# A tokenizer, attention and expert block on one core: a new order of the work at four places

## The chip, the cores and the metric

The kernel runs on one core of a Trainium2 chip. The time is the device time of one execution in microseconds (us); of several executions the median is given. A core has five engines with a queue of instructions each, worked off in order: PE (TensorE, matrix products; it also transposes by a product with the unit matrix), DVE (VectorE), ACT (ScalarE), POOL (GpSimd) and SP (SyncE, here only for DMAs). They wait for each other by semaphores. POOL also issues the indirect DMAs, those whose rows go to addresses that were computed.

## The reference

32 images of 3x64x64 become 16 tokens each, 32 texts have 128 tokens of 192 numbers. Cut to what matters:

```python
xs = concatenate([x] + [shift(x, s) for s in four_shifts])   # 15 channels
t  = patches of 16x16 of xs, 3840 numbers each
h  = layernorm(t) * gamma + beta @ W + b                     # 32 x 16 x 192
h  = concatenate([h, txt], axis=1)                           # 32 x 144 x 192
h  = h + attention(layernorm(h))                             # 12 heads of 64, causal, softmax
x  = layernorm(h)
p, e = top_k(softmax(x @ Wr), 2); p = p / p.sum()            # 8 experts
pos  = how many earlier (token, choice) chose the same expert
keep = pos < 864                                             # 1.5 * 4608 / 8
h  = h + sum over the two choices of p * keep * (gelu(x @ w1[e] + b1[e]) @ w2[e] + b2[e])
```

## The kernel before, in words

Products that need more than half precision are made from split numbers: a 16-bit high part, written by ACT, and the 16-bit rest, written by DVE or POOL ("low"), so one product is three to five matmuls.

**Tokenizer.** 128 partitions hold 32 images x 4 rows of patches; the four patches of such a row are the windows 0 to 3. For each window DVE makes statistics (`stats`), POOL the power of -1/2 (`scale`, two operations), ACT writes the normalized window twice (`window`: `nx` in 32 bits, `nxh` in 16), POOL subtracts them (`nxl`, L345). PE transposes `nxh` and `nxl`, ACT and DVE copy the transposes out of PSUM (`evac_t`), PE multiplies (`products`), DVE adds the bias (`him`). Beside it SP loads the weights of the attention in four lots into two places of `stage`; ACT (`split_hi`) and DVE (`split_lo`) split them, and a place is loaded again once both are done. After the last window POOL builds the masks. Then all engines meet (a barrier), `himg_d` holds the image tokens.

**Pairs.** 18 pairs of 2x128 tokens: pairs 0 and 1 are the image tokens of 16 images each, pairs 2 to 17 two texts each, which also see the keys and values of their images. They run in a software pipeline of steps: in step `s` each engine works off a list, written out by hand, of calls `f(off, ...)`, where `off` says that the call belongs to pair `s - off`; a pair that doesn't exist is left out. For one pair:
- step -1: layernorm (`stats`, `aggr`, `var_x` on DVE, `inv_x` on POOL, `norm_x`, `high_x`, `low_x`), `transpose_x`
- step 0: ten projections `item(0, n)`, n < 6 for queries and keys, then values; ACT writes the high part (`high`), DVE the low part (`low`, semaphore `pjl`). Two PSUM banks `pj` take turns.
- step 1 (and a part of step 2): four rounds `scores(1, d)`, each with two units u = 2d, 2d + 1 of three heads: `rowmax` on DVE, `exps` and `cast` on ACT, `low_p` on POOL, `transpose_p` on PE, `evac` on DVE, `pv` on PE; after two units `inv`, `norm` (DVE), `high_a` (ACT), `low_a` (POOL). The next scores need the banks `sps` that `exps` reads.
- step 2: `transpose_a`, `evac_a` and the output product `merge` (18 matmuls for each half), `residual`, layernorm (`stats2`, `aggr2`, `var_h`, `inv_h`)
- step 3: `norm_h`, `high_r`, `low_r`, `transpose_r`, `router`, top two experts, `count` (how many before chose the same)
- step 4: slots in the buffer `xg_d` of the experts' rows (`pick`, `slot`, `address`, `send_to`), then four indirect DMAs on POOL (`send`), which scatter the two halves of the pair to the slots of their two choices.

The list ends with step 22, so pair 17 has five steps in which ever fewer calls are left. An image's rows get their slots only when the texts of all earlier images are counted. `place_images(v, ch, 0, 3)` computes them for three of four tiles of image rows at the end of step 18, POOL scatters these six times at the end of step 19, and the fourth tile comes after the steps. The chain of small DVE operations waits at each link for the one before (`ch.here`, `ch.after`).

`init_pool` clears `v16`, `vi`, `pi` and `tb` on POOL ahead of step -1, and raises `init`, which SP awaits at step 0 and the others at step 1.

**Experts.** For each expert 864 rows in 7 blocks of 128 (the last of 96). Step t makes the first product of expert t and the second of expert t - 1. The first is 12 parts q, each of 128 hidden numbers (m) by one half of the rows (hf): five matmuls, ACT's gelu, ACT's copy `h` in 16 bits, DVE's rest (`hld`). After some q, by the table `F2AT`, PE makes one block of the second product (19 matmuls); DVE weights it (`y2`), POOL adds it to the output by an indirect DMA. The first add of an expert waits until all of the expert before have landed. Beside it the next expert's rows are loaded and transposed, its weights loaded and split.

## Time and profile before

| what | us |
| --- | --- |
| median of 3 runs | 845.35 |
| the runs | 844.38 to 846.76 |
| the profiled execution | 847.61 |
| its span, first to last instruction | 845.70 |
| PE busy | 735.6 |
| DVE busy | 639.2 |
| ACT busy | 590.9 |
| POOL busy | 514.5 |

The profile is of one execution. The span is what the rows cover; 1.91 us of the execution lie outside it. Busy times of matmuls are modelled ends of pipelined work. PEld is the load of PE's weights. The granted clock is the share of 2.4 GHz that TensorE got, so 0.5 is 1.2 GHz. Rows give the line of the kernel, the operation, what it writes and reads, and in brackets the idle time before it and what ended that.

### The profile page before, as it was taken

How to read it: one execution, taken by the hardware profiler on the slowest of the kernel's cores; microseconds unless marked ns; L12 is line 12 of the kernel's file. 1: busy time of each engine (PE TensorE's matmuls, PEld its weight loads, DVE VectorE, ACT ScalarE, POOL GpSimd, SP SyncE). 2: the span in 40 equal slices, each digit the busy share in tenths (PEclk: the TensorE clock that was granted, in tenths of full speed). 3: DMA queues.
4: the chain of work that ended last, by engine and by line, in shares of the span. 5: the costliest groups of instructions: out<-in, count | busy, mean ns of one | idle time of the engine just before them, and what ended most of it. 6: DMA issues, size and time to landing. Idle time of an engine off the chain costs nothing.

```text
span 845.7 us, 25377 instructions
## 1 busy us (share of the span) xinstructions
PE 735.6 (87%) x9539; PEld 612.3 (72%) x9539; DVE 639.2 (76%) x1830; ACT 590.9 (70%) x1383; POOL 514.5 (61%) x612
## 2 busy tenths in 40 slices
PE   3689389999999999999999999986407999999994
PEld 3689257888788888888888888865303677777774
DVE  7892368889999999999999999878253666666651
ACT  1775168888788888888888888874135776676660
POOL 7666425565577877778777787676460244445555
PEclk9899699999999999999999999989556999999998
DMA  9961113111111212112121131400105655665223
GB/s 282 253 152 29 47 58 100 36 39 28 24 45 49 55 30 55 49 49 55 31 55 49 50 90 41 122 27 15 34 8 166 161 116 125 148 144 92 30 28 40
DMA packets 97034, 63.60 MB, mean 75 GB/s; under 512 B 48046, under 2 KB 91547, under 8 KB 96656
## 3 DMA queue, kind: packets, MB, share of 16 engines
q1 hardware_dynamic: 85648, 51.24, 23.2%
q0 software_dynamic: 11264, 10.74, 7.7%
q8 instruction: 76, 1.25, 0.6%
q14 instruction: 46, 0.38, 0.2%
HBM read 39.60 MB, written 24.15 MB: 75 GB/s over the span
## 4 chain that ended last, share of the span: by engine, by line
PE 61%; DVE 8%; ACT 7%; issue 7%; POOL 4%; DMA 1%; POOLq 0%; ACTq 0%; SPq 0%; DVEq 0%
PE pj L679 9%; PE pj L1732 7%; PE po L794 6%; PE pj L685 6%; PE po L1747 5%; PE sps L717 4%; PE ptp L1747 4%; PE ops L1732 3%; PE po L783 2%; DVE xn L1037 2%; PE ptp L736 2%; PE ops L758 2%; PE ptp L737 2%; ACT p L1364 2%; PE sps L724 2%
## 5 line engine op out<-in xcount | busy, mean ns | idle before, releaser
L1837 POOL DMA_INDIRECT out<-y,tok x56 | 91.7, 1637 | 116.1 <-DVE y L1804 105.7
L1527 POOL TENSOR_TENSOR pl<-p,ph 128x384 f16<-128x384 f32 x144 | 131.8, 917 | 41.0 <-ACT ph L1382 38.5
L1364 ACT ACTIVATE p<-sps,nm 128x144 f32<-128x144 f32 (+1 forms) x432 | 128.8, 390 | 9.9 <-DVE nm L900 8.9
L679 PE MATMUL pj<-xt,wqkvh 128*128 128x256 f16 x648 | 107.3, 275 | 3.8 <-ACT xt L1418 1.5
L1815 DVE TENSOR_TENSOR h<-g,h 128x432 f16<-128x432 f32 x96 | 58.3, 607 | 68.7 <-ACT h L1766 68.6
L1576 POOL DMA_INDIRECT xg_d<-rows,sli x64 | 66.4, 1037 | 45.0 <-DVE sli L1227 35.8
L910 DVE COPY pt<-ptp 128x896 f16<-128x896 f16 (+1 forms) x144 | 86.1, 608 | 4.1 <-PE ptp L740 2.2
L938 DVE SCALAR_TENSOR_TENSOR qk<-pj,qk 128x512 f16<-128x512 f32 x108 | 73.6, 681 | 16.0 <-ACT qk L1347 15.0
L900 DVE TENSOR_REDUCE nm<-sps 128x3 f32<-128x432 f32 (+1 forms) x144 | 81.9, 590 | 4.9 <-PE sps L724 4.4
L1382 ACT ACTIVATE ph<-p 128x384 f16<-128x384 f32 x144 | 74.3, 537 | 15.3 <-PE ptp L740 13.9
L679 PE MATMUL pj<-xt,wqkvl 128*128 128x256 f16 x432 | 83.0, 274 | 0.0
L1536 POOL TENSOR_TENSOR a<-a 128x384 f16<-128x384 f32 x72 | 65.6, 911 | 21.1 <-ACT a L1392 20.1
L1347 ACT ACTIVATE qk<-pj 128x512 f16<-128x512 f32 x108 | 66.8, 618 | 13.5 <-PE pj L679 13.5
L679 PEld LDWEIGHTS pj<-xt,wqkvh 128*128 128x128 f16 x648 | 58.6, 98 | 17.1 <-ACT xt L1418 7.3
L1761 ACT ACTIVATE g<-pj,b1t 128x432 f32<-128x432 f32 x64 | 39.2, 613 | 41.2 <-PE pj L1732 41.2
L736 PE MATMUL ptp<-ident,ph 128*128 128x128 f16 x432 | 63.0, 220 | 0.9 <-POOL pl L1527 0.8
L794 PE MATMUL po<-woh,at 128*128 128x192 f16 x432 | 62.0, 253 | 1.3 <-DVE at L993 1.3
L737 PE MATMUL ptp<-ident,pl 128*128 128x128 f16 x432 | 62.9, 220 | 0.0
L1766 ACT ACTIVATE h<-g 128x432 f16<-128x432 f32 x96 | 54.0, 563 | 3.4
L765 PE MATMUL ops<-v,pt 128*128 128x65 f16 x432 | 54.5, 194 | 0.0
L764 PE MATMUL ops<-v,pt 128*128 128x65 f16 x432 | 54.5, 193 | 0.0
L794 PE MATMUL po<-wol,at 128*128 128x192 f16 x216 | 54.4, 252 | 0.0
(251 smaller groups left out, 2397.3 us busy)
## 6 DMA issues: line engine op xcount, KB each, us to landing
stage<-in_L_ffn_w SPq DMA_DIRECT2D x16, 384.0 KB, 6.2
xg_d<-zbuf SPq DMA_DIRECT2D x8, 588.0 KB, 5.5
xg<-xg_d SPq DMA_DIRECT2D x8, 588.0 KB, 4.6
stage<-in_L_ffn_w SPq DMA_DIRECT2D x8, 576.0 KB, 5.9
out<-h SPq DMA_DIRECT2D x36, 96.0 KB
vi<-vimg_d SPq DMA_DIRECT2D x192, 16.2 KB
hin<-in_txt SPq DMA_DIRECT2D x16, 192.0 KB, 2.8
hres<-in_txt SPq DMA_DIRECT2D x16, 192.0 KB, 3.1
```

Source lines behind the costliest of these rows:

```text
L679: mm = pe.matmul(bank[:, t * 256:(t + 1) * 256], (wqkvh, wqkvl)[w][:, b, c:c + P], xt[:, q, e, :], start=i == 0, stop=i == 4)
L736: pe.transpose(bank[:, r * P:(r + 1) * P], ph[:, u % 2, r, :], ident[:, :])
L737: mm = pe.transpose(bank[:, (3 + r) * P:(4 + r) * P], pl[:, u % 2, r, :], ident[:, :])
L794: mm = pe.matmul(po[:, j * D:(j + 1) * D], at[:, j, z, c, :], w[:, c, :], start=n == 0, stop=n == 17)
L900: v.tensor_reduce(nm[:, u % 2, :], sps[u % 2][:, 0:3 * SEQ].rearrange("p (r c) -> p r c", r=3)[:, :, lo:SEQ], X, ALU.max, negate=True).the ...
L910: v.tensor_copy(pt[:, u % 2, 0:n, :], ptp[u % 2][:, 0:n * P].rearrange("p (n c) -> p n c", n=n)).then_inc(S["ptv"], 1)
L1364: i = a.activation(p32[:, u % 2, r, lo:SEQ], sps[u % 2][:, r * SEQ + lo:(r + 1) * SEQ], ACT.Exp, bias=nm[:, u % 2, r:r + 1])
L1382: a.activation(ph[:, u % 2, :, :], p32[:, u % 2, :, IT:SEQ], ACT.Copy).then_inc(S["phd"], 1)
L1527: g.tensor_tensor(pl[:, u % 2, :, :], p32[:, u % 2, :, IT:SEQ], ph[:, u % 2, :, :], ALU.subtract).then_inc(S["pll"], 1)
L1732: mm = pe.matmul(f1b[q % 3][:, 0:HALF], (w1h, w1l)[w][:, par, b, m * P:(m + 1) * P], xgt[:, par, e, hf * HALF:(hf + 1) * HALF], start=n == ...
L1747: mm = pe.matmul(f2b[u % 2][0:BLK[u], 0:D], h16[:, pr, z, c, u * P:u * P + BLK[u]], w[:, pr, c, :], start=False, stop=n == 17)
L1837: g.indirect_dma_start(out, bass.IndirectOffsetOnAxis(ap=tok[0:n, 1 - par, u, :], axis=0), y2[0:n, 1 - par, u, :], None, compute_op=ALU.ad ...
```

## The change

Seven things change. In the tokenizer, `scale(1)` goes ahead of the loop, `window` writes `nxh` first and `nx` after it, `split_lo` of lot n follows one window later, and the last two lots are split after the loop. POOL runs step -1 ahead of `init_pool`. `scores` and `pv` wait for the projections that they read rather than for all. The image rows of tile t get their slots by `place_img(off, k)`, seven pieces (k = 0 to 6) strewn over DVE's list, five steps after the pair that completes the count (pairs 5, 9, 13, 17), and are scattered one step later. Steps 17 to 22 become one list, for all engines but SP. The first product takes the first half of the rows for all m, and then the second half. The second product of expert t does its blocks 0 to 2 in step t, and 3 to 6 in step t + 1.

The lists of steps before 17 are those of before, moved into `if s < TAIL`, with the `place_img(5, k)` and `send_img(6, kk)` that are shown.

```diff
+TAIL = 17
...
                 weights(1)
+                scale(1)
                 for w in range(4):
...
-                    if w < 3:
+                    if 0 < w < 3:
                         scale(w + 1)
...
-                    a.activation(nx[:, :, :, :], shifted, ACT.Identity, bias=enm[:, w:w + 1], scale=ers[:, w:w + 1]).then_inc(e_nx, 1)
                     if w >= 2:
                         a.wait_ge(e_tp, 8 * (w - 1))
+                        a.wait_ge(e_lo, w - 1)
                     a.activation(nxh[:, w % 2].rearrange("p s (r c) -> p s r c", c=16), shifted, ACT.Identity,
                                  bias=enm[:, w:w + 1], scale=ers[:, w:w + 1]).then_inc(e_hi, 1)
+                    if w:
+                        a.wait_ge(e_lo, w)
+                    a.activation(nx[:, :, :, :], shifted, ACT.Identity, bias=enm[:, w:w + 1], scale=ers[:, w:w + 1]).then_inc(e_nx, 1)
...
                     evac_t(a, w, 1, 0)
+                    if w < 2:
+                        split_hi(a, w, *SPLITS[w])
+                for w in range(2, 4):
                     split_hi(a, w, *SPLITS[w])
...
-                    split_lo(v, w, *SPLITS[w])
+                    if 0 < w < 3:
+                        split_lo(v, w - 1, *SPLITS[w - 1])
                 out_of_psum(3)
+                split_lo(v, 3, *SPLITS[3])
...
+                if d < 2:
+                    wait(pe, "pjl", 10 * p + 3 * (d + 1))
                 if d == 0:
-                    wait(pe, "pjl", 10 * p + 6)
...
+                if u % 2 == 0:
+                    wait(pe, "pjl", 10 * p + 7 + u // 2)
                 if u == 0:
-                    wait(pe, "pjl", 10 * p + 10)
...
+            else:
+                scores(1, 0); transpose_a(2, 0, 0); transpose_p(2, 6); pv(2, 5); item(0, 0); transpose_p(2, 7); transpose_a(2, 0, 1); pv(2, 6)
+                scores(1, 1); pv(2, 7); transpose_r(3); transpose_p(1, 0); item(0, 1); transpose_p(1, 1); pv(1, 0); scores(1, 2)
+                router(3); item(0, 2); transpose_p(1, 2); transpose_a(2, 1, 0); pv(1, 1); transpose_p(1, 3); item(0, 3); scores(1, 3)
+                transpose_a(2, 1, 1); pv(1, 2); pv(1, 3); merge(2, 0); merge(2, 1); transpose_p(1, 4); item(0, 4); transpose_p(1, 5)
+                scores(0, 0); item(0, 5); count(3); pv(1, 4); transpose_p(1, 6); transpose_a(1, 0, 0); item(0, 6); pv(1, 5)
+                transpose_p(1, 7); scores(0, 1); transpose_a(1, 0, 1); pv(1, 6); pv(1, 7); item(0, 7); transpose_r(2); transpose_p(0, 0)
+                transpose_p(0, 1); item(0, 8); router(2); pv(0, 0); scores(0, 2); transpose_a(1, 1, 0); pv(0, 1); item(0, 9)
+                transpose_a(1, 1, 1); transpose_p(0, 2); merge(1, 0); scores(0, 3); merge(1, 1); pv(0, 2); transpose_p(0, 3); transpose_p(0, 4)
+                count(2); pv(0, 3); transpose_p(0, 5); pv(0, 4); transpose_a(0, 0, 0); transpose_p(0, 6); pv(0, 5); transpose_a(0, 0, 1)
+                transpose_p(0, 7); pv(0, 6); transpose_r(1); pv(0, 7); router(1); transpose_a(0, 1, 0); transpose_a(0, 1, 1); merge(0, 0)
+                merge(0, 1); count(1); transpose_r(0); router(0); count(0)
...
                 if isb(p):
+                    ch.after(v, "tid")
                     ch.done(v.tensor_copy(r_[:, :, TC], tid[:, :]), "row")
...
+            def place_img(off, k):
+                p = s - off
+                if not live(p) or image_after(p) is None:
+                    return
+                a = image_after(p)
+                t = slice(a, a + 1)
+                if k == 0:
+                    wait(v, "cpd", p + 1)
+                    if a == 0:
+                        ch.done(v.tensor_tensor(ppi[:, :], seli[:, :], iota8[:, :], ALU.mult), "pi")
+                        ch.after(v, "pi")
+                        ch.done(v.tensor_reduce(pki[:, 0:1], ppi[:, :], X, ALU.add), "pi")
+                        ch.after(v, "pi")
+                        ch.done(v.scalar_tensor_tensor(tidi[:, :], pki[:, 0:1].broadcast_to((P, 4)), float(SEQ - IT), ppos[:, :], ALU.mult,
+                                                       ALU.add), "pi")
+                    ch.done(v.tensor_tensor(selt[:, t, :, :], tb[:, 8 * a * NE:8 * (a + 1) * NE].rearrange("p (t j e) -> p t e j", t=1, j=8),
+                                            seli[:, :].unsqueeze(1).unsqueeze(1).broadcast_to((P, 1, NE, 8)), ALU.mult), "pi")
+                else:
+                    ch.after(v, "pi")
+                if k == 1:
+                    ch.done(v.tensor_copy(rimg[:, t, TC], tidi[:, t]), "pi")
+                    ch.done(v.tensor_reduce(posa[:, t, :], selt[:, t, :, :], X, ALU.add), "pi")
+                if k == 2:
+                    ch.done(v.tensor_tensor(posa[:, t, :], posa[:, t, :], cimg[:, t, :], ALU.add), "pi")
+                if k == 3:
+                    ch.done(v.tensor_tensor(ohpa[:, t, :, :], ohimg[:, t, :, :], posa[:, t, :].unsqueeze(2).broadcast_to((P, 1, 2, NE)),
+                                            ALU.mult), "pi")
+                if k == 4:
+                    ch.done(v.tensor_reduce(pka[:, t, :], ohpa[:, t, :, :], X, ALU.add), "pi")
+                if k == 5:
+                    ch.done(v.scalar_tensor_tensor(sla[:, t, :], iximg[:, t, :], float(CAP), pka[:, t, :], ALU.mult, ALU.add), "pi")
+                    ch.done(v.tensor_scalar(ova[:, t, :], pka[:, t, :], float(CAP), 65536.0, ALU.is_ge, ALU.mult), "pi")
+                if k == 6:
+                    v.tensor_tensor(slia[:, t, :], sla[:, t, :], ova[:, t, :], ALU.add).then_inc(S["sldi"], 1)
...
+                inv_both(4)
+                place_img(5, 0)
+                rowmax(1, 0)
...
+                inv(2, 2)
+                place_img(5, 1)
+                send_to(4)
...
+                low(0, 2)
+                place_img(5, 2)
+                inv(2, 3)
...
+                top_at(3)
+                place_img(5, 3)
+                low(0, 3)
...
+                keep_k(0)
+                place_img(5, 4)
+                norm_x(-1)
...
+                inv_total(3)
+                place_img(5, 5)
+                evac(1, 2)
...
+                aggr2(2)
+                place_img(5, 6)
+                shares(3)
...
+            else:
+                norm_h(3); both(4); low(1, 9); rowmax(1, 0); rowmax(1, 1); inv(2, 2); evac(2, 6); norm(2, 2)
+                pick(4); inv_both(4); evac(2, 7); evac_a(2, 0); fill(4); slot(4); start_at(3); rowmax(1, 2)
+                rowmax(1, 3); inv(2, 3); evac(1, 0); norm(2, 3); low(0, 0); evac(1, 1); address(4); next_ids(4)
+                send_to(4); place_img(4, 0); rowmax(1, 4); logits(3); rowmax(1, 5); top(3); place_img(4, 1); low(0, 1)
+                evac(1, 2); inv(1, 0); evac(1, 3); norm(1, 0); top_at(3); shift(3); chosen(3); place_img(4, 2)
+                one_hot(3); place_img(4, 3); rowmax(1, 6); evac_a(2, 1); rowmax(1, 7); low(0, 2); low(0, 3); inv(1, 1)
+                total(3); norm(1, 1); inv_total(3); place_img(4, 4); shares(3); place_img(4, 5); both(3); inv_both(3)
+                residual(2); evac(1, 4); stats2(2); fill(3); aggr2(2); low(0, 4); rowmax(0, 0); rowmax(0, 1)
+                counted(3); var_h(2); evac(1, 5); evac(1, 6); norm_h(2); low(0, 5); inv(1, 2); evac(1, 7)
+                norm(1, 2); pick(3); start_at(2); rowmax(0, 2); evac_a(1, 0); rowmax(0, 3); inv(1, 3); slot(3)
+                norm(1, 3); low(0, 6); address(3); evac(0, 0); send_to(3); evac(0, 1); logits(2); low(0, 7)
+                top(2); next_ids(3); top_at(2); shift(2); chosen(2); rowmax(0, 4); rowmax(0, 5); inv(0, 0)
+                one_hot(2); norm(0, 0); low(0, 8); evac_a(1, 1); low(0, 9); evac(0, 2); total(2); place_img(4, 6)
+                inv_total(2); shares(2); both(2); inv_both(2); fill(2); next_ids(2); rowmax(0, 6); rowmax(0, 7)
+                residual(1); stats2(1); evac(0, 3); aggr2(1); evac(0, 4); var_h(1); inv(0, 1); counted(2)
+                norm(0, 1); evac(0, 5); pick(2); start_at(1); norm_h(1); slot(2); address(2); evac(0, 6)
+                inv(0, 2); send_to(2); norm(0, 2); evac_a(0, 0); evac(0, 7); inv(0, 3); norm(0, 3); logits(1)
+                top(1); top_at(1); shift(1); chosen(1); one_hot(1); total(1); inv_total(1); shares(1)
+                both(1); inv_both(1); fill(1); next_ids(1); evac_a(0, 1); residual(0); stats2(0); counted(1)
+                aggr2(0); pick(1); var_h(0); slot(1); start_at(0); address(1); send_to(1); norm_h(0)
+                logits(0); top(0); top_at(0); shift(0); chosen(0); one_hot(0); total(0); inv_total(0)
+                shares(0); counted(0); both(0); pick(0); inv_both(0); slot(0); fill(0); address(0)
+                place_img(0, 0); send_to(0); place_img(0, 1); next_ids(0); place_img(0, 2); place_img(0, 3); place_img(0, 4); place_img(0, 5)
+                place_img(0, 6)
+
+        def image_after(p):
+
+            t, r = divmod(p - NPAIR_A - 3, 4)
+            return t if r == 0 and t >= 0 else None
...
+            else:
+                high_r(3); evac_a(2, 0); exps(1, 0); exps(1, 1); cast(1, 0); cast_i(1, 0); cast(1, 1); cast_i(1, 1)
+                high_a(2, 2); high(0, 0); exps(1, 2); exps(1, 3); cast_i(1, 2); evac_r(3); cast(1, 2); cast(1, 3)
+                cast_i(1, 3); high_a(2, 3); high(0, 1); exps(1, 4); exps(1, 5); evac_a(2, 1); cast(1, 4); high(0, 2)
+                cast_i(1, 4); cast(1, 5); cast_i(1, 5); high(0, 3); high_a(1, 0); exp_r(3); exps(1, 6); exps(1, 7)
+                high_a(1, 1); cast(1, 6); cast_i(1, 6); high(0, 4); cast(1, 7); cast_i(1, 7); exps(0, 0); exps(0, 1)
+                high(0, 5); evac_a(1, 0); high_r(2); cast(0, 0); cast(0, 1); cast_i(0, 0); cast_i(0, 1); high_a(1, 2)
+                high(0, 6); exps(0, 2); high(0, 7); evac_r(2); exps(0, 3); high_a(1, 3); cast(0, 2); cast_i(0, 2)
+                cast(0, 3); cast_i(0, 3); evac_a(1, 1); high(0, 8); exp_r(2); high(0, 9); high_a(0, 0); exps(0, 4)
+                exps(0, 5); cast(0, 4); cast_i(0, 4); exps(0, 6); cast(0, 5); cast_i(0, 5); cast(0, 6); cast_i(0, 6)
+                exps(0, 7); high_a(0, 1); cast(0, 7); cast_i(0, 7); evac_a(0, 0); high_r(1); high_a(0, 2); evac_r(1)
+                high_a(0, 3); exp_r(1); evac_a(0, 1); high_r(0); evac_r(0); exp_r(0)
...
+            def send_img(off, kk):
+                p = s - off
+                if not live(p) or image_after(p) is None:
+                    return
+                t = image_after(p)
+                wait(g, "sldi", t + 1)
+                send_image(g, t, kk)
...
+                low_i(1, 3)
+                send_img(6, 0)
+                inv_x(-1)
...
+                send(4, 1, 1)
+                send_img(6, 1)
+                inv_h(2)
...
+            else:
+                low_i(2, 6); low_i(2, 7); low_p(2, 7); low_r(3); low_p(1, 0); low_i(1, 0); low_p(1, 1); low_i(1, 1)
+                low_a(2, 2); low_i(1, 2); low_p(1, 2); low_p(1, 3); low_i(1, 3); low_a(2, 3); send(4, 0, 0); send(4, 0, 1)
+                low_p(1, 4); low_p(1, 5); low_i(1, 4); low_i(1, 5); send(4, 1, 0); send(4, 1, 1); low_a(1, 0); low_p(1, 6)
+                low_i(1, 6); low_p(1, 7); low_i(1, 7); low_a(1, 1); inv_h(2); low_r(2); low_p(0, 0); low_i(0, 0)
+                low_i(0, 1); low_p(0, 1); low_a(1, 2); send(3, 0, 0); low_p(0, 2); low_a(1, 3); low_p(0, 3); low_i(0, 2)
+                low_i(0, 3); send(3, 0, 1); send(3, 1, 0); low_i(0, 4); low_p(0, 4); send(3, 1, 1); low_a(0, 0); low_p(0, 5)
+                low_i(0, 5); low_p(0, 6); inv_h(1); low_i(0, 6); low_a(0, 1); low_p(0, 7); low_i(0, 7); low_r(1)
+                send(2, 0, 0); low_a(0, 2); send(2, 0, 1); low_a(0, 3); send_img(4, 0); send(2, 1, 0); send(2, 1, 1); send_img(4, 1)
+                inv_h(0); send(1, 0, 0); send(1, 0, 1); low_r(0); send(1, 1, 0); send(1, 1, 1); send(0, 0, 0); send(0, 0, 1)
+                send(0, 1, 0); send(0, 1, 1); send_img(0, 0); send_img(0, 1)
...
-                    m, hf = divmod(q, 2)
+                    hf, m = divmod(q, 6)
...
-                if two and q in F2AT:
-                    u, tt, pr = F2AT[q], t - 1, 1 - par
+                if q in F2AT and (one, two)[F2AT[q][0]]:
+                    lag, u = F2AT[q]
+                    tt, pr = t - lag, (par + lag) % 2
+                    if u == 3:
+                        wait(pe, "hld", NQ * (tt + 1))
                     if u == 0:
-                        wait(pe, "hld", NQ * (tt + 1))
+                        wait(pe, "hld", NQ * tt + 6)
...
-                if two and q - 1 in F2AT:
-                    second(F2AT[q - 1])
+                if two and q == 0:
+                    second(1, 2)
+                if q - 1 in F2AT and (one, two)[F2AT[q - 1][0]]:
+                    second(*F2AT[q - 1])
...
-        F2AT = {0: 0, 2: 1, 4: 2, 6: 3, 8: 4, 9: 5, 11: 6}
+        F2AT = {0: (1, 3), 2: (1, 4), 3: (1, 5), 5: (1, 6), 9: (0, 0), 10: (0, 1), 11: (0, 2)}
...
-            for s in range(-1, NPAIR + 5):
+            for s in range(-1, last + 1):
                 f(s, s % 2)
...
-                run(lambda s, par: step_sp(sp, s, par))
+                run(lambda s, par: step_sp(sp, s, par), NPAIR + 4)
...
                 c = Chain("pchain")
+                step_pool(g, -1, 1)
                 init_pool(g, c)
-                run(lambda s, par: step_pool(g, s, par))
-                g.wait_ge(S["sldi"], 2)
-                for kk in range(2):
-                    send_image(g, 3, kk)
+                for s in range(TAIL + 1):
+                    step_pool(g, s, s % 2)
```

## Rows read from the trace of the kernel before

**Rows 1.** Busy us (count) by stage: PE, PEld, DVE, ACT, POOL; clock; DMA

```profile
452.34:478.75 26.41, 26.28 (x405) 22.52 (x401) 24.86 (x80) 22.63 (x64) 19.95 (x29) 1.00 0.19 48
531.55:557.95 26.40, 26.14 (x399) 22.24 (x395) 23.13 (x72) 21.09 (x60) 18.32 (x27) 1.00 0.35 90
557.95:586.70 28.75, 21.18 (x328) 17.93 (x324) 21.64 (x74) 16.27 (x49) 19.89 (x30) 0.88 0.05 14
586.70:603.52 16.82, 10.75 (x92) 9.16 (x92) 7.25 (x36) 4.10 (x7) 6.76 (x7) 0.59 0.02 5
603.52:622.28 18.76, 1.89 (x30) 1.42 (x30) 6.56 (x48) 5.55 (x9) 11.45 (x12) 0.58 0.13 43
622.28:641.92 19.64, 2.52 (x21) 2.00 (x22) 10.30 (x24) 2.91 (x4) 8.10 (x6) 0.50 0.25 67
641.92:659.46 17.54, 15.08 (x81) 7.66 (x82) 9.22 (x26) 14.51 (x25) 0.00 (x0) 0.85 0.70 207
659.46:822.91 163.45, 161.40 (x1477) 124.73 (x1478) 103.03 (x258) 115.53 (x200) 78.53 (x48) 1.00 0.50 101
822.91:845.70 22.79, 11.13 (x133) 10.93 (x133) 2.92 (x7) 0.00 (x0) 13.12 (x9) 0.84 0.36 37
```

**Rows 2.** Timeline of POOL and DVE in the tokenizer: start, us, what, idle before

```profile
26.21 5.94 POOL L345 TENSOR_TENSOR nxl<-raw,nxh 128x2592 f16<-128x2592 f32 x1 [2.03 <-ACT nxh L379]
...
41.24 5.12 POOL L345 TENSOR_TENSOR nxl<-raw,nxh 128x2592 f16<-128x2592 f32 x1 [5.38 <-ACT nxh L379]
...
67.29 5.12 POOL L345 TENSOR_TENSOR nxl<-raw,nxh 128x2592 f16<-128x2592 f32 x1 [5.37 <-issue]
...
28.60 6.57 DVE L421 TENSOR_TENSOR wel<-wg,weh 128x2880 f16<-128x2880 f32 x1 [1.40 <-ACT weh L384]
...
83.82 0.36 DVE L427 SCALAR_TENSOR_TENSOR him<-ops,cb 128x192 f32<-128x192 f32 x1 [3.94 <-PE ops L482]
```

**Rows 3.** Timeline of POOL and DVE after the barrier at 86.95

```profile
87.10 5.57 POOL L1506 MEMSET vi<- 128x6240 f16 x1
...
93.66 0.70 POOL L1544 TENSOR_TENSOR rstd<-ve,halfc 128x2 f32<-128x2 f32 x1
...
90.19 2.51 DVE L976 TENSOR_SCALAR ve<-mv 128x2 f32<-128x2 f32 x1
```

**Rows 4.** The chain that ended last, in order of time: start, us, what

```profile
452.34 1.29 DVE xn L1037 x2
...
582.94 0.36 DVE ppi L1306
...
586.59 0.06 DVE slia L1326
```

**Rows 5.** Timeline of PE after the last full step

```profile
557.15 0.74 PE L717 MATMUL sps<-qk 64*128 64x144 f16 x18
...
576.45 0.74 PE L717 MATMUL sps<-qk 64*128 64x144 f16 x18
...
597.89 0.34 PE L794 MATMUL po<-woh,at 128*128 128x192 f16 x1 [0.65 <-DVE at L993]
```

**Rows 6.** Timeline of POOL and DVE behind the last residual

```profile
606.28 1.04 POOL L1329 DMA_INDIRECT xg_d<-rimg,slia  x1 [0.20 <-issue]
...
613.72 0.92 POOL L1568 TENSOR_TENSOR rows<-xn,rows 128x384 f16<-128x384 f32 x1
...
622.28 0.16 DVE L1227 TENSOR_TENSOR sli<-sl,ov 128x4 int32<-128x4 f32 x1 [2.00 <-DMA xg_d<-rows,sli]
```

**Rows 7.** Timeline of POOL and DVE at the end

```profile
828.12 1.55 POOL L1837 DMA_INDIRECT out<-y,tok  x1 [2.52 <-DMA out<-y,tok]
...
839.24 1.44 POOL L1837 DMA_INDIRECT out<-y,tok  x1 [0.30 <-issue]
...
834.08 0.41 DVE L1804 TENSOR_SCALAR y<-po,wsel 96x192 f32<-96x192 f32 x1 [1.15 <-PE po L1747]
```

More of the change, by code:

```diff
@@ L1795, in choose, with second @@
                     v.tensor_tensor(wsel[r, par, 2, b], wsel[r, par, 0, b], wsel[r, par, 1, b], ALU.add).then_inc(S["sel"], 1)
-            def second(u):
-                tt, n = t - 1, BLK[u]
+            def second(lag, u):
+                tt, pr, n = t - lag, (par + lag) % 2, BLK[u]
                 wait(v, "f2d", NB * tt + u + 1)
```

394 lines of the change are left out of this document (171 added, 223 removed).

## The prediction

> **What bounds the kernel now.** I read the table of stages first [rows 1]. In a full step of the pair loop (one row stands for all of them) PE is busy 26.28 of 26.41 us at clock 1.00, and DVE 24.86: PE bounds, DVE has 1.5 us to spare. The last full step is the same. Then come four stretches in which no engine is bound: 28.75 and 16.82 us in which the last pair's attention and output product run, 18.76 us of its routing, 19.64 us until the first expert product. The reader sees the granted clock fall there, 0.88, 0.59, 0.58, 0.50. From 641.92 the experts run: 17.54 us for the first, in which PE is idle 2.46, then 163.45 us with PE busy 161.40, and 22.79 us of end.
>
> The timelines and the chain of waits tell what these stretches wait for. In the tokenizer POOL's subtraction `nxl`, its power of -1/2 and two ACT passes follow each other in a ring [rows 2]. After the barrier POOL clears `vi` and other tiles for 6.5 us, and only then computes pair 0's `rstd` [rows 3]. In each step the DVE writes of `xn` stand on the chain, and later the image addresses do: ten operations from 582.94 to 586.65 [rows 4]. The last pair's four rounds of scores start 6.43 us apart (557.15 to 576.45), and its output product takes from 597.89 until DVE's residual at 603.52 [rows 5]. Behind it six image scatters hold POOL from 606.28 to 613.72, and `low_r` of the last pair waits for them; its slots are written at 622.28 after 2.00 us of waiting for the scatters of pair 16 [rows 6]. At the end seven scatters follow at 1.85 us each [rows 7].
>
> **The change, part by part.** Signs are changes of the time.
>
> 1. *Tokenizer: -2.0.* The second window's power and its `nxh` move out of the ring, so between the first two `nxl` (32.15 to 41.24) one ACT pass of about 2.6 us stays of 9.1: at most -6.5. The third and fourth window keep power, `nxh`, `nx`, `nxl` in a row, so nothing more is won per window. Against it: the power now stands ahead of the first `nxl` on POOL. It comes while DVE makes the first `wel`, and DVE and POOL hold each other off: the second `wel` (28.60, 6.57 us) ended 3.0 us after `nxl` (32.15). That delays the first `nxl`, and the second `wel`, by some 0.8: the other bound is +0.8. The moved `split_lo` also lets the loads of the next weights start later; the last `wol` is then split after `him`, beside the store of `him`. PE runs 11.4 us of transposes and products after the last `nxl` (72.41 to 83.82), so PE, not POOL, sets the end, and I take a third of the larger bound.
>
> 2. *Pair 0 before the clearing: -2.8.* DVE's `ve` began at 90.19 and took 2.51 us, until `vi` was cleared (92.67); `rstd` came at 93.66. If nothing is cleared first, `rstd` can follow at about 90.4: -3.3. The 6.5 us of clearing then run beside pair 0's projections; what a DVE operation can lose there is what `ve` lost, 2.3 at most. I take +0.5, since only operations like `ve` are shown to be held, and no wait for `init` is reached before step 1.
>
> 3. *Image rows inside the steps: +3.5.* Steps 10 and 14 get 12 and 9 small DVE operations. The ten of before took 3.7 us for three tiles; I take 0.2 to 0.3 each, 2.6 and 1.8 us, against 1.5 us of idle DVE. The first of them stand right behind `xn` and ahead of `rowmax(1, 0)`, where DVE is on the chain, so little is hidden: 2.3 and 0.9. Four scatters of 1.24 us join POOL in steps 11 and 15; POOL is busy 19.95 of 26.41 us and `low_a`, `low_p` and `inv_h` are queued behind them: +0.3 for both. The ends are +1 (all the spare time used) and +11 (each operation held by a whole POOL instruction, below). The finer `pjl` waits cost nothing in these steps, whose projections are a step old; `next_ids` marks `tid` a step before `fill` asks for it.
>
> A DVE operation that meets a POOL instruction can be held until its end: `ve` ended with the clearing of `vi` [rows 3]. POOL is busy 76% of a step; with some 0.45 us left of an instruction of 0.9, 21 operations would lose 0.34 each, +7 beyond the sum above. The Trainium skill (SBUF — State Buffer, "SBUF: two separate sides") says that the port pair which the two engines share is an exclusive lock, taken for a whole instruction by whichever starts first, also against a DVE operation with two SBUF inputs. The trace agrees in `ve` and `wel`; by that rule alone the time would be 827.5 rather than 820.4.
>
> 4. *Own order for the last two pairs, to the last residual: -11.5.* Steps 17 to 22 become one list: pair 17's scores begin after its item 4, pair 16's units 4 to 7 fill pair 17's waits, and items 5 to 9 lie between. From 531.55 to the residual (603.52) were 72.0 us, in which DVE was busy 23.13 + 21.64 + 7.25 = 52.0. Of these the 3.7 of image addresses go and 1.5 for one image tile come: 49.8 us, which no order shortens. ACT needs 41.5 and POOL 45. The output product that stands last took 5.6 us, with no DVE work beside it. For waits that the new order doesn't cover I take 5: 49.8 + 5.6 + 5.1 = 60.5. The ends: -3.7, if nothing but the addresses goes; -19, with no wait left and the product at full clock (3.3).
>
> 5. *From the residual to the slots: -6.0.* The six scatters (7.4 us of POOL, of which `low_r` lost 6.2) are spread over steps 11, 15 and the list. In their place two scatters of pair 16, ordered ahead of `low_r(0)`, cost 2.5 on POOL, 1.6 of it beyond the normalization that runs meanwhile. Pair 16's other two are ordered behind `low_r(0)` and landed before the slots are ready: -2.0. One image operation now precedes the slots: +0.5. Together 18.76 - 6.2 + 1.6 - 2.0 + 0.5 = 12.7. The ends are -3 and -8. From the slots to the first product the same work stays, six scatters included: 19.64, no change. SP's queue keeps its steps; pair 16's store is issued well before residual 17 asks for it.
>
> 6. *Experts by halves: -6.2.* The end keeps four blocks of seven: seven took 11.2 us (822.91 to 834.08), so 1.6 each, -4.8. The three others run in the first expert, whose 2.46 us of PE idle hide half of them: +2.3. In between each expert still has seven blocks, on a PE that is full: 0. So PE ends 2.5 earlier, its last `y` at 831.6. The scatter of the last expert no longer starts late (828.12, after its predecessor's landed): three are out before, and four at 1.85 against blocks at 1.6 leave the last one 0.75 behind PE. It starts at about 833.0 and ends 6.46 later, as now (839.24 to 845.70): 839.5. The ends: -2.5, if the scatters lag as now; -8.5, if the first expert hides all.
>
> The sum is -2.0 - 2.8 + 3.5 - 11.5 - 6.0 - 6.2 = -25.0. The profiled execution took 847.61 us, 845.70 of it span; it would take 822.6. The median of the runs, 845.35, becomes 820.4.
>
> **The rivals.**
>
> A. *Rounds paced by their own latency.* Scores, `rowmax`, `exps` and the next scores need the 6.43 us of before, whatever fills the gaps; then term 4 is only -3.7 and the time 828.2. For it: DVE was idle 20 of 72 us and still the rounds came no closer. Against it: full steps also make four rounds in 26.4 us while PE does ten items beside them, so waits of one pair do hide work of another. 0.20.
>
> B. *The experts fall behind ACT.* Items 6 to 8 of each expert now have no second product beside them. PE needs (161.40 - 49 x 1.6)/84 = 0.99 us for a first product, ACT 115.53/84 = 1.38. If PE waited for the difference at the five products without a second one, that is 2.0 us an expert, 13.7 in all; the three banks let PE run ahead, so I price it at half: 827.3. 0.07.
>
> C. *Holds at full price in the steps*: each of the 21 operations loses 0.34 us to a POOL instruction, 827.5 (term 3, where the Trainium skill's page is named). For it: `ve`, held 2.3 us. Against it: the ten addresses of before, held by nothing in most cases, took 0.37 each with their waits. 0.08.
>
> D. *The clock, on the other side.* PE's work from 531.55 to the residual, weighted by its clock (26.14 x 1.00 + 21.18 x 0.88 + 10.75 x 0.59), is 51 us at 2.4 GHz. Were the new list so loose that PE dropped to 1.2 GHz at its start and stayed there, the work alone would take 102 us, 30 more than now: 862. It decides from a mean of 0.58, where the stretch takes 88 us and eats all other gains. For it: 0.59 in the third stretch. Against it: 1.00 and 0.88 while items and attention run together. 0.03.
>
> That the change does nothing can't be: work is moved out of stretches that are on the chain. A larger gain, near the far ends of terms 4 to 6, has 0.07 (812).
>
> **How the numbers follow.** My forecast has 0.55. Its own range, from terms 4 and 3, is 814 to 826. The range 812 to 830 takes in A, B and C. A measurement of this kernel tells 0.3%, 2.5 us, from no change. Every case but D is faster by more; of D's 0.03 a third falls within 0.3%: 0.97, 0.01, 0.02.
>
> **What would show it.** In the profile of the changed kernel: the first projection 4 to 5 us earlier; steps 10 and 14 longer by some 2 and 1 us; the last residual about 60 us after the last list begins, and its slots 13 us later; three second-product blocks in the first expert, four after the last, and the span ending about 8 us after the last `y`. It would be wrong if the rounds of pair 17 kept 6.4 us, if PE had gaps in items 6 to 8 of each expert, or if the clock stayed under 0.6 in the list.

## The result and the profile after

The changed kernel takes 830.26 us, the median of 4 runs (829.61 to 833.62); the kernel before took 845.55 us beside it, the median of 4. The ratio is 0.9828, 95% interval 0.9803 to 0.9853. The prediction was 820.4, with a range of 812 to 830: the sign was right, the gain was 15 us and not 25, and the time lies just above the range. The profiled execution took 829.61 us, 827.5 of it span.

In the order of the chain of waits, the start first: the timeline of DVE and POOL of the changed kernel. The columns are start, duration, what, and in brackets the idle time before it.

```profile
81.46 0.36 DVE L432 SCALAR_TENSOR_TENSOR him<-ops,cb 128x192 f32<-128x192 f32 x1 [6.87 <-PE ops L489]
...
88.56 0.17 DVE L998 TENSOR_SCALAR ve<-mv 128x2 f32<-128x2 f32 x1
...
88.81 0.70 POOL L1623 TENSOR_TENSOR rstd<-ve,halfc 128x2 f32<-128x2 f32 x1 [4.18 <-DVE ve L998]
```

The last tokens (`him`) come 2.4 us earlier than in [rows 2], and `rstd` another 2.5 earlier than in [rows 3], where `ve` took 2.51 us and now takes 0.17. Then the steps, in the chain of waits; `xn` of L1059 marks the start of a step.

```profile
341.17 1.29 DVE xn L1059 x2
...
350.09 1.25 issue
...
369.37 1.29 DVE xn L1059 x2
```

Step 10, the first with an image tile, takes 28.20 us and not 26.41. The 1.25 us of "issue" at 350.09 stand where DVE works on one small image operation, `posa`, whose shortest time in this kernel is 0.16:

```profile
350.05 1.36 DVE L1275 TENSOR_TENSOR posa<-posa,cimg 128x8 f32<-128x8 f32 x1
```

From the start of step 10 to that of step 17 the changed kernel needs 188.48 us (341.17 to 529.65), the kernel before 184.90 (346.65 to 531.55). Of the difference 1.8 us lie in step 10, 1.3 in step 14, the second with an image tile, and 0.7 in step 12, which has none.

Now the stages from step 17 on, as busy times and counts of each engine, the clock and the DMA share: the list up to the last residual, from there to the last slots, from there to the first expert product, and seven experts.

```profile
529.65:596.89 67.24, 55.08 (x837) 46.84 (x833) 59.22 (x184) 41.66 (x117) 47.41 (x65) 0.92 0.18 48
596.89:608.79 11.90, 1.90 (x30) 1.43 (x30) 5.66 (x41) 3.31 (x6) 5.70 (x6) 0.70 0.07 18
608.79:628.38 19.59, 2.53 (x22) 2.00 (x23) 10.08 (x23) 5.15 (x7) 7.84 (x6) 0.50 0.26 68
640.48:805.30 164.82, 163.80 (x1500) 125.21 (x1499) 105.99 (x266) 117.19 (x204) 79.37 (x49) 1.00 0.56 111
```

The first row answers to three of [rows 1], which sum to 71.97 us with 52.02 of DVE. The list is only 4.7 us shorter, and DVE (the third busy time of the row) is busy 7.2 us longer in it. The timeline of DVE and POOL in the list shows with what:

```profile
544.71 2.49 DVE L1120 TENSOR_TENSOR oh<-iota,ix 128x32 f16<-128x32 f32 x1
...
565.26 3.33 DVE L1233 TENSOR_SCALAR tid<-tid 128x2 f32<-128x2 f32 x1
...
581.59 1.99 DVE L1059 TENSOR_SCALAR xn<-h,mv,rstd 128x192 f32<-128x192 f32 x2 [0.37 <-POOL rstd L1631]
...
564.82 1.04 POOL L1655 DMA_INDIRECT xg_d<-rows,sli  x1 [2.29 <-DVE sli L1250]
565.89 0.93 POOL L1606 TENSOR_TENSOR pl<-p,ph 128x384 f16<-128x384 f32 x1
566.76 0.92 POOL L1615 TENSOR_TENSOR a<-a 128x384 f16<-128x384 f32 x1
567.63 0.92 POOL L1606 TENSOR_TENSOR pl<-p,ph 128x384 f16<-128x384 f32 x1
```

`tid` adds a number to two elements of each partition. Its median over the kernel is 0.161 us; here it takes 3.33 and ends at 568.59, just after POOL's third subtraction in a row (568.55). Behind it on DVE stand the maxima of pair 17's third round; the scores of its four rounds begin at 553.39, 558.52, 564.91 and 574.65.

At the end, DVE's `y` and POOL's scatters of the last expert:

```profile
808.64 0.41 DVE L1904 TENSOR_SCALAR y<-po,wsel 128x192 f32<-128x192 f32 x1
...
818.14 0.41 DVE L1904 TENSOR_SCALAR y<-po,wsel 96x192 f32<-96x192 f32 x1 [1.15 <-PE po L1847]
...
809.33 1.54 POOL L1936 DMA_INDIRECT out<-y,tok  x1 [3.40 <-DVE y L1904]
...
821.07 1.44 POOL L1936 DMA_INDIRECT out<-y,tok  x1 [0.30 <-issue]
```

The last scatter starts 2.9 us behind the last `y`, and the span ends 6.4 after it, as in [rows 7].

### The profile page after: what moved, and what is told of

It is laid out like the page before. It is cut to its first block, busy times and chain, and to the rows that moved or that the text cites. A ratio compares the mean times of both kernels' runs of the same rounds, so it can differ in the third digit from the quotient of the medians.

```text
span 827.5 us, 25417 instructions
## 1 busy us (share of the span) xinstructions
PE 730.3 (88%) x9539; PEld 606.4 (73%) x9539; DVE 646.9 (78%) x1848; ACT 591.1 (71%) x1383; POOL 511.0 (62%) x612
## 3 DMA queue, kind: packets, MB, share of 16 engines
q8 instruction: 76, 1.25, 0.7%
## 4 chain that ended last, share of the span: by engine, by line
PE 59%; DVE 13%; ACT 8%; issue 6%; POOL 2%; DMA 1%; POOLq 0%; ACTq 0%; DVEq 0%; SPq 0%
PE pj L686 9%; PE po L803 7%; PE pj L692 6%; PE pj L1829 5%; PE po L1847 4%; PE sps L725 4%; PE ptp L1847 4%; PE ops L1829 3%; DVE xn L1059 3%; PE po L792 2%; PE ptp L744 2%; PE ops L767 2%; PE ptp L745 2%; DVE nm L922 2%; PE sps L732 2%
## 5 line engine op out<-in xcount | busy, mean ns | idle before, releaser
L744 PE MATMUL ptp<-ident,ph 128*128 128x128 f16 x432 | 62.8, 219 | 0.2
```

What stands on the lines that cost most here:

```text
L744: pe.transpose(bank[:, r * P:(r + 1) * P], ph[:, u % 2, r, :], ident[:, :])
```

## The experiments

For the list a measure is needed. I call what a DVE operation takes beyond the shortest one of the same operation and shape, in the stretch and the 60 us ahead of it, its hold, and add up those over 0.25 us, instruction by instruction (the expectations of e5 and e6 give 12.3 for the changed kernel, which comes from a coarser count). The stretch goes from the `xn` that opens step 17 to the last residual.

| kernel | us | DVE busy | holds | clock |
| --- | --- | --- | --- | --- |
| before, profiled run | 71.97 | 52.02 | 2.7 | 0.86 |
| same steps, in e3 | 68.30 | 51.92 | 2.7 | 0.93 |
| same steps, in e4 | 70.55 | 52.06 | 2.7 | 0.85 |
| e1, old lists, one image tile | 70.43 | 51.88 | 3.2 | 0.85 |
| changed | 67.24 | 59.22 | 11.7 | 0.92 |
| e2, `tid` moved | 68.45 | 58.87 | 11.4 | 0.90 |
| e5, two places reordered | 62.86 | 54.10 | 6.9 | 0.92 |
| e6, changed, short low parts | 57.47 | 48.45 | 0.6 | 0.94 |
| e7, before, short low parts | 67.24 | 49.28 | 0.7 | 0.90 |
| e10, four places reordered | 68.01 | 56.01 | 8.2 | 0.87 |
| e11, the same list | 62.77 | 52.48 | 5.0 | 0.92 |

**e1: the changed kernel with the old lists.**

```
-TAIL = 17
+TAIL = NPAIR + 5        # the old branch of each list, up to step 23
```

> The changed kernel, with the old lists kept for steps 17 to 22 (image rows still sent inside the steps, two of them now in step 19 and two after step 22). Theory 1: the own order is worth little, since DVE's small operations are held by POOL for some 9 us in it; before, 72.0 us passed from step 17 to the last residual, 3.7 of them image addresses that are now elsewhere, so 68 to 70 here against 67.2 with the own order, and the time is 832 to 834. Rival: the own order is worth the 7.8 us that the prediction gave it beyond the addresses (11.5 - 3.7), and it is some later stretch that lost them: 838 or more, with 67 to 69 us less likely to be seen to the last residual than 72.

834.01 us, ratio 0.9843 (0.9823 to 0.9864). The time is theory 1's, the 838 of the rival is excluded. The stretch, 70.43 us, was a little longer than the 68 to 70 of theory 1, though it holds the operations of one image tile instead of three; its clock was 0.85. So the new order of the list ("own order") as made is worth some 1 to 4 us: 1.3 by the two ratios, 3.8 by the medians, 3.2 by the stretches. From the last residual to the last slots this kernel needs 12.2 us (600.48 to 612.68), nearly the 11.9 of the changed one: so what the prediction's fifth term gained comes from the image scatters that left the end, not from the own order.

**e2: one held operation moved.**

```
-  top(2); next_ids(3); top_at(2); ...
+  top(2); top_at(2); ...
-  fill(3); aggr2(2); ...
+  fill(3); next_ids(3); aggr2(2); ...
```

> The changed kernel, with one DVE operation moved in the last list: the two-element addition to the token ids of pair 14 (tid) from behind the maxima of pair 15's router to right behind the fill that it follows. Theory 1: its 3.33 us at 565.26 are a hold by three POOL instructions in a row, on the chain to pair 17's third and fourth round; where it goes POOL has a gap, so tid takes 0.2 to 0.5 and the last residual comes 2 to 3 us earlier: 827 to 828. Rival 2: the rounds are paced by their own latency, and DVE's wait was time to spare: the same, 830 +- 0.7. Rival 3: the hold hops to the next operation with operands in SBUF only: tid is short, another takes 2 us or more, and the time stays.

830.73 us, ratio 0.980 (0.978 to 0.982): not told apart from the changed kernel. Rival 3 was right. In the timeline of DVE `tid` now takes 0.17. Two maxima and their indices pass in normal time, and then `dl`, a difference of two SBUF tiles, takes its place; it ends at 569.61, after three POOL subtractions, of which the last ends at 569.57:

```profile
554.89 0.17 DVE L1233 TENSOR_SCALAR tid<-tid 128x2 f32<-128x2 f32 x1
...
566.75 2.85 DVE L1096 TENSOR_TENSOR dl<-mx 128x16 f32<-128x16 f32 x1
```

So the hold belongs to the moment, POOL's row of subtractions, and not to the operation. To win, DVE must have other work for that moment.

**e5: work on PSUM while POOL is busy.** The two largest holds, `oh` and `tid`, are got around:

```
-  chosen(3); place_img(4, 2); one_hot(3); place_img(4, 3); rowmax(1, 6); evac_a(2, 1); rowmax(1, 7); ...
+  chosen(3); rowmax(1, 6); evac_a(2, 1); rowmax(1, 7); low(0, 2); low(0, 3); inv(1, 1); norm(1, 1)
+  place_img(4, 2); one_hot(3); place_img(4, 3); ...
-  top(2); next_ids(3); top_at(2); shift(2); chosen(2); rowmax(0, 4); rowmax(0, 5); inv(0, 0); ...
+  top(2); rowmax(0, 4); rowmax(0, 5); inv(0, 0); norm(0, 0); low(0, 8); evac_a(1, 1); low(0, 9)
+  next_ids(3); top_at(2); shift(2); chosen(2); one_hot(2); ...
   # ACT: exp_r(2) behind exps(0, 5)
```

> The changed kernel, with two places of DVE's last list reordered: where POOL works off a row of instructions without a gap, DVE gets its operations on PSUM first (maxima of the scores, copies of transposes, low parts), and the one-hot of pair 14 and the ids, indices, differences and one-hot of pair 15 after them; ACT's exponentials of pair 15's router go behind two units of pair 17. Theory 1: holds by POOL are what the list lost; they fall from 12.3 us to some 7, the maxima of pair 16's last and pair 17's third round come 2 to 3 us earlier each, and the last residual 4 us earlier: 826. Rival 2: the rounds are paced by their own latency: no change, 830. Rival 3: the holds hop once more: their sum stays at 11 or more, and the time too.

824.91 us, ratio 0.9742 (0.9720 to 0.9763), below the whole interval of the changed kernel. Holds fell to 6.9, the list to 62.86 us, while POOL's work in it stayed what it was (47.34 us, and 47.41 in the changed kernel); `oh` takes 0.18 us. The scores of pair 17 now start 5.8 us apart (550.86 to 568.40). Theory 1 was right. The stage:

```profile
529.33:592.19 62.86, 54.83 (x837) 46.89 (x833) 54.10 (x184) 41.33 (x117) 47.34 (x65) 0.92 0.20 53
```

**e6 and e7: POOL's subtractions cut, in both lists.** Only 8 columns of one head are left of each from step 17 on.

```
+  k = slice(0, 1) if s >= 17 else slice(0, 3)      # and IT:IT + 8 for IT:SEQ, the same for low_a
```

> The changed kernel, leaving out nearly all of POOL's low parts of the softmax and of the attention's output from step 17 on (8 columns of one head are left of each), so that POOL hardly occupies the shared ports. Theory 1: the holds over 0.25 us fall from 12.3 to 3 or less, DVE's busy time in the list from 59.2 to 50, and the list shortens from 67.2 to 57 to 59 us: by more than POOL's own share of a round's latency, which the same cut in the old list measures. Rival: only that latency, 4 to 6 us, as in the old list.

> The kernel before with the same work left out from step 17 on. DVE had only 2.2 us of holds over 0.25 us there, so what it gains is POOL's share of the latency of the rounds, 0.9 us for each unit's and each half's low part where it is on the chain: 4 to 6 us of the 68 to 72 to the last residual, by every theory.

e6 820.66 us (two runs), ratio 0.9695 (0.9664 to 0.9726); e7 843.03, ratio 0.9959 (0.9939 to 0.9980). The stages of e6 and of e7, up to the last residual:

```profile
530.35:587.82 57.47, 53.18 (x837) 46.40 (x833) 48.45 (x184) 41.26 (x117) 28.59 (x65) 0.94 0.21 58
```

```profile
531.07:598.31 67.24, 54.81 (x815) 47.05 (x811) 49.28 (x179) 41.35 (x116) 26.01 (x63) 0.90 0.16 44
```

By the medians the same cut takes 9.6 us from the changed kernel (830.26) and 3.8 from the one before (846.81 beside e7); by the ratios it is 1.3% and 0.4%, some 11 and 3.5 us, the second a little less than the 4 to 6 expected. POOL loses the same 19 us in both (47.41 to 28.59, 44.97 to 26.01), but DVE loses 10.8 us of busy time in the new list and 2.7 in the old steps. DVE's own instructions are untouched and its holds fell from 11.7 to 0.6: what it lost was waiting for POOL. The new list then takes 57.5 us, three less than the prediction's 60.5; but the cut also shortens the wait of each round for POOL's part, so that this is not the list without holds alone.

**e3 and e4: single parts on the kernel before.** Diffs as in the change: the experts by halves alone, the tokenizer alone.

> The kernel before with the experts by halves alone. Theory: from the first expert product to the end 199.1 us as in the changed kernel, 4.7 less than before: 840.7. Rival: the term of the prediction, -6.2, was right and the stretch lost 1.5 us to something of the tail ahead of it (a later start of the weights): 839.2. In both the last y comes 2.4 us earlier; they differ in the distance from there to the last scatter.

> The kernel before with the reordered tokenizer alone. Theory: him ends 2.0 to 2.4 us earlier, and all that follows with it: 843.0. Rival: the step -1 behind the barrier gave more than its 2.8 and the tokenizer less, so that this is within 0.5 us of before.

e3 842.22 us, ratio 0.9956 (0.9931 to 0.9981). Theory and rival differ in the distance from the last `y` to the last scatter, and theory was right in that. From the first expert product (638.56) to the end (837.7) 199.1 us pass, as in the changed kernel, some 4.6 less than before; the last `y` comes 189.7 us after that product instead of 192.2, and the last scatter 2.9 us behind the `y`. e4 843.92, ratio 0.9967 (0.9955 to 0.9978): theory, 2.8 us; `him` begins at 80.40, 3.4 us earlier than in the kernel before. Both kernels also ran the old steps 17 to 20 unchanged, in 68.3 and 70.6 us instead of 72.0: that stretch differs by 3.7 us between executions, with clocks of 0.93, 0.85 and 0.86. Against the 68.3 of e3 the new list would have gained 1.1 us and not 4.7.

**e8: second products earlier.**

```
-  F2AT = {0: (1, 3), 2: (1, 4), 3: (1, 5), 5: (1, 6), 9: (0, 0), 10: (0, 1), 11: (0, 2)}
+  F2AT = {0: (1, 3), 1: (1, 4), 3: (1, 5), 4: (1, 6), 7: (0, 0), 9: (0, 1), 11: (0, 2)}
```

> The changed kernel with another table of the second product: its blocks 3 to 6 after items 0, 1, 3 and 4, its blocks 0 to 2 after items 7, 9 and 11 of the same expert. Theory: the 1.5 us by which the last term of the prediction was too large are the scatters' lag: the first of the last expert started 11.7 us before the last, six steps of 1.85, and 8.8 before the last y, so that three were not out when the four last blocks began. With the blocks two items earlier the first scatter starts 2 to 3 us earlier, the last one 0.7 to 1.4 behind the last y instead of 2.9: -1.5, 828.7. Rival: the scatters of the expert before have not landed by then, and the first waits for them: -0.3 or nothing. Second rival: PE waits for ACT at the pairs of items without a block, +0.1 to 0.3 an expert, and the time is the same or longer.

842.73 us, ratio 0.9966 (0.9947 to 0.9985): 12 us slower than the changed kernel. PE waits in each expert, but not for ACT: seven waits for `y` sum to 9.6 us, where the changed kernel shows 0.9. The timeline of PE and DVE:

```profile
664.55 0.24 PE L1843 MATMUL po<-b2r,ones 128*128 128x192 f16 x1 [1.49 <-DVE y L1904]
...
663.12 0.95 DVE L603 SCALAR_TENSOR_TENSOR w1l<-stage,w1h 128x768 f16<-128x768 f32 x1
663.99 0.41 DVE L1904 TENSOR_SCALAR y<-po,wsel 96x192 f32<-96x192 f32 x1
```

The PSUM bank is the reason: the blocks take two banks in turn, block 0 needs the one that block 6 of the expert before has filled, and DVE's `y` of that block stands behind the low part of item 5 and a split of the next weights. The theory had looked at the scatters alone; neither rival named this wait. It pointed to the place of `y` in DVE's list.

**e9: `y` one place earlier on DVE.**

```
-  if two and q == 0: second(1, 2)
-  if q - 1 in F2AT and (one, two)[F2AT[q - 1][0]]: second(*F2AT[q - 1])
+  if q in F2AT and (one, two)[F2AT[q][0]]: second(*F2AT[q])
```

> The changed kernel, with DVE weighting a block of the second product (y) right behind the low part of the item that the block follows on PE, and not behind that of the next item. Theory: in the changed kernel the last expert's first block left PE at 805.7 and its y came at 808.64, because DVE's low part of the next item, which waits for two ACT passes, stood ahead; the other blocks in the same way. With y some 2 us earlier the seven scatters, 1.85 us apart, start 2 us earlier and the last one 0.7 to 1.0 us behind the last y instead of 2.9: -2, 828.2. Rival: the first scatter then waits until the adds of the expert before have landed, and only 0.5 us is won: 829.8.

826.55 us, ratio 0.9779 (0.9755 to 0.9804): the median is 3.7 us lower, but its five runs lie between 824.22 and 829.38 and its interval just touches that of the changed kernel. The profile tells more. The span from the first expert product to the end fell from 199.1 to 194.4 us (627.99 to 822.4), more than expected: 1.4 at the end, where the last scatter now follows the last `y` by 1.55 us, and the rest in between. That end, and the stage of the same seven experts:

```profile
814.34 0.41 DVE L1904 TENSOR_SCALAR y<-po,wsel 96x192 f32<-96x192 f32 x1 [1.15 <-PE po L1847]
...
815.89 1.44 POOL L1934 DMA_INDIRECT out<-y,tok  x1 [0.30 <-issue]
```

```profile
640.19:801.75 161.56, 161.56 (x1499) 126.07 (x1497) 105.85 (x266) 116.86 (x204) 79.57 (x49) 1.00 0.57 114
```

161.56 us against 164.82: 0.47 less for each expert, although PE's row had shown it busy 163.80 of 164.82.

**e10 to e12: put together.** The list of e5 and the `y` of e9, and two more places (pair 16's normalization behind `evac_a(0, 0)`, POOL's `low_a(0, 2)` and `low_a(0, 3)` ahead of the scatters `send(2, ...)`, which are pair 15's). e11 and e12 add, behind PE's last `count`, products that nobody reads:

```
+  for _ in range(80):        # e12: 92, and two behind each group of transposes
+      pe.matmul(pj[1][:, 0:384], ident[:, :], <ident three times side by side>, start=True, stop=True)
```

> The reordered last list (24.91 over 800 by itself) with the earlier y of the run beside it, and two more places of the list reordered: pair 16's normalization behind the copies and the norm of pair 17's second to last unit, and its scatters on POOL behind the low parts that the last output product waits for. Theory: -2 for y, -1 for the two places, where the normalization was held by 1.9 us and the low parts stood behind two scatters of 1 us: 822. Rival: holds hop and the two places give nothing: 823.

> The same kernel with 80 products of 384 columns, whose result nobody reads, on PE behind the last count, where PE has little to do for 20 us and the granted clock stood at 0.50. Theory: the clock returns to 1.00, the transposes of the first expert's rows take half (0.84 us becomes 0.45), the first two products 1.8 us instead of 3.75, and 1 to 2 us are won: 820.5. Rival: ACT and DVE set the pace of the first items, so that nothing is won; or the clock falls again in the idle time that is left: the same as without.

> The kernel of the run with 80 idle products, with 92 of them and two more behind each group of transposes of the first expert's rows. There the clock was 1.00 until 620, 0.93 in the 4 us of the transposes and 0.64 in the 4 us of the first products, after 3.0 us in which PE had nothing to do. Theory: without that gap the clock stays at 1.00, the first two products take 1.9 us instead of 3.3, and 1 us is won beyond what the list does: 818.7. Rival: the clock falls all the same at the transposes, which PE works off with waits between them, and the time is the same, 819.7.

e10 821.80 us, ratio 0.9710 (0.9696 to 0.9724); e11 819.65, 0.9687 (0.9674 to 0.9701); e12 819.14, 0.9671 (0.9656 to 0.9687). e10 is faster than both given kernels; its 822 and the rival's 823 can't be told apart. e11 and e12 aren't told apart either, and of their lead over e10 only a part can be the products' doing. The stages of e12 and of e11 at the first expert products:

```profile
624.00:628.00 4.00, 3.53 (x19) 1.61 (x18) 0.40 (x2) 2.25 (x3) 0.00 (x0) 1.00 1.08 351
```

```profile
624.00:628.00 4.00, 3.98 (x15) 1.76 (x15) 0.00 (x0) 1.90 (x2) 0.00 (x0) 0.64 1.10 358
```

In e11 the idle products ended 3.0 us ahead of the transposes, and the clock was down at the first products; e12 closed the gap and kept 1.00. From the first expert product to the end it needs 193.5 us, e11 194.4, e10 194.6: some 1 us for the clock, which the times don't resolve. The rest of the difference in the profiles is in the list, 68.01 us in e10 and 62.77 in e11 (63.2 in e12), the same instructions. DVE's timeline in e10, then in e11:

```profile
545.16 2.35 DVE L1096 TENSOR_TENSOR dl<-mx 128x16 f32<-128x16 f32 x1
```

```profile
545.34 0.17 DVE L1096 TENSOR_TENSOR dl<-mx 128x16 f32<-128x16 f32 x1
```

e10's profiled run took 825.78 us, 4 above its median: one execution in which this operation met POOL's subtractions.

## Why the prediction was right and wrong

| term | predicted | measured in the profiled executions |
| --- | --- | --- |
| 1 and 2, to the start of step 10 | -4.8 | -5.5 (346.65 to 341.17) |
| 3, steps 10 to 16 | +3.5 | +3.6 (188.48 - 184.90) |
| 4, step 17 to the last residual | -11.5 | -4.7 (67.24 - 71.97) |
| 5, residual to slots | -6.0 | -6.9 (11.90 - 18.76) |
| slots to first product | 0 | 0 (19.59 - 19.64) |
| 6, experts | -6.2 | -4.7 (199.12 - 203.78) |
| sum | -25.0 | -18.2 |

**Start and steps: right in size, in part by luck.** `ve` is free, and the clearing beside pair 0's projections cost nothing that can be seen (`rstd` 4.85 earlier, the first scores 4.84). The tokenizer gave 3.4 in e4 and 2.4 here, where its first weights also came 0.6 later. Over all profiles `him` begins at 82.3 to 83.8 with the old order and at 79.6 to 82.0 with the new one, so the gain is known to some 1 us, and the third of a bound was a guess that came out. The image operations cost what was priced, but by another working: 17 of the 21 took 0.11 to 0.26, and the holds of the other four make 3.3 us (`posa` 1.2 and `sla` 0.44, each in steps 10 and 14). That is rival C at about half its price, where the sum had put no hold at all. Why step 12 is 0.7 longer is open; the `xn` that opens it is held for 1.3 us by POOL's subtractions, but so is that of step 16, which is no longer than before.

**Term 4 failed, in the sentence "49.8 us, which no order shortens".** It took DVE's durations from the old steps as if they were those of the new place. Of the small operations on SBUF (the 17 kinds counted at the end), 17 of 46 began while POOL was at work in the old stretch and 34 of 49 in the new list, and they grew: DVE was busy 59.22 us and not 49.8. DVE's idle time came out better than priced, 8.0 us against 5.6 + 5.1. That the holds are POOL's, and that they lengthen the list, is shown from both sides: with POOL's work cut, DVE's busy time fell by 10.8 us (e6; 2.7 in the old list, e7), and with the order changed at two places, POOL's work untouched, the list fell by 4.4 us and the time by 5 (e5). The mechanism stood in the prediction, as rival C, but priced for the 21 image operations in the steps alone and at 0.34 us each, as if a hold ended with the POOL instruction that was running. The Trainium skill (SBUF — State Buffer, "SBUF: two separate sides") describes the port pair of DVE and POOL as a lock that is taken for a whole instruction; the runs agree and go further: `tid` waited through three POOL instructions in a row. That the next POOL instruction took the lock ahead of it is my reading; the trace shows only that it ended 0.04 us after the third.

**Rival A came close in time (828.2), not in mechanism.** The rounds of pair 17 started 7.1 us apart, more than the 6.43 of before; with two holds got around and POOL's work untouched they need 5.8 (e5), with POOL's part cut 5.5 (e6, 551.10 to 567.49). So their own latency didn't pace them. B and D did not occur as stated: in the seven experts PE's waits in the trace are 0.9 us, all for `y` and none for ACT, and the clock of the list was 0.92.

**Term 5 was right** (-6.9, priced -6.0), and e1 shows that the scatters in the steps carry it.

**Term 6: PE's part was right** (last `y` 2.4 us earlier, priced 2.5), the scatters' part was not. The step that failed is "three are out before, and four at 1.85 against blocks at 1.6 leave the last one 0.75 behind PE": only the first was out when `y` of the third came, because each `y` stood behind the next item's low part on DVE (808.64, while PE had left that block for the next item at 805.67). So 2.9 us between the last `y` and the last scatter, and not 1.4. "A PE that is full: 0" was also off by 0.2 an expert (23.54 against 23.35 us), and e9 shows that waits for `y` stood behind it.

**The median.** The sum was made on an execution that took 2.3 us more than the median of its kernel; the profiled one of the changed kernel took 0.65 less than its own. So 18.0 us between the profiled executions are 15.3 between the medians, and the old steps 17 to 20 alone differ by 3.7 us between executions. Of the 9.9 us by which the forecast missed, 6.8 are term 4, 1.5 term 6, some 3 this, and the small gains of the other terms (1.5) go against them. The 6.8 carry the spread of the old stretch: measured against e3's execution of it they would be 10.4.

## What to carry to other kernels

When two engines are to be packed tighter, re-price each one's work for the neighbours it will get: durations read where the other engine was idle are not those of the new place. Where POOL has a row of elementwise instructions, give DVE operations that read PSUM, and put the small SBUF-to-SBUF ones into POOL's gaps; look for the duration of a tiny operation against its own median. A result that another engine or a DMA queue waits for goes ahead of work that itself waits, even if PE looks full, and a stretch in which little is bound should be read in more than one execution before its length is used.

## What the runs showed of the hardware

- A DVE operation on two elements took up to 3.33 us beside POOL (median 0.161), through three POOL instructions. I counted 17 kinds of small operations with all operands in SBUF (`xn`, `ve`, `tid`, `oh`, `dl`, `posa` and the like) in the changed kernel from 100 to 620 us: of 175 that began while POOL was idle none took over 0.25 us more than the shortest of its kind, of 80 that began in one of its elementwise instructions 27, of 51 that began in a scatter 3. In the same kernel reductions and reciprocals in SBUF (`sm`, `pk`; longest 0.188), maxima of 8 and their indices (0.171) and everything that reads PSUM (copies, `low`, `rowmax`) never showed it.
- The same list took 68.0 or 62.8 us: in e10 `dl` came 0.50 us ahead of POOL's subtractions and was held until their end, in e11 it came 0.94 ahead and passed. The holds over 2 us in the lists (`oh`, `tid`, `dl` in e2 and e10) all began while an indirect scatter of POOL's was running, with its next subtraction 0.16 to 0.63 us ahead; but others passed unheld beside one (`dl` of e11 at 545.34, in a scatter from 545.30). A scatter isn't needed: `posa` in e1 began in a subtraction at 563.38 and took 1.91 us, through three POOL subtractions. What decides between passing and being held was not settled.
- PE at 163.80 busy of 164.82 us still had 3.3 us to give: its modelled busy time hides waits between products.
- The granted clock answers to products whose result nobody reads: with them up to and between the transposes it stood at 1.00 from 620 on (e12), where it is 0.50 in the changed kernel until 632; that was worth some 1 us here.
